# Expert weights split during the attention, normalised rows made by GpSimd, and the keys' bias added by a matmul

## The diff under test

Four things change. The expert weights leave the row stage: each of the 32 heads loads one quarter of an expert, 128x512, into one tile, and GpSimd splits it in three operations between two of the head's masks. The normalisation of the rows and the second part of the split rows go from VectorE to GpSimd; means and reciprocal deviations of a chunk of four tiles get two buffers. The keys' bias is no longer added in both evacuations: a matmul of a two-row tile of ones against the bias in two f16 parts adds it in PSUM. With that, ScalarE's four 128x128 key evacuations become one of 128x512, and VectorE's four too.

```diff
 # gpsimd, one step of the row stage
-                at = ahead_tile(i, p, 0, more)
-                if at:
-                    ...
-                    pool.wait_ge(s[f"stage_in{tl % 2}"], ...)
-                    g.tensor_tensor(hi, w, ws_col[:].to_broadcast([P, E]), ALU.mult)
-                    lnk(g.tensor_tensor(w, w, ws_col[:].to_broadcast([P, E]), ALU.mult))
-                    g.tensor_tensor(lo, w, hi, ALU.subtract).then_inc(s["stage_free"], 1)
+                at = ahead_tile(i, p, ROWS_AHEAD, more)
+                if at:
+                    n, u, tl, ii = at
+                    if tl == 0:
+                        pool.wait_ge(s["rs4_done"], count(ii * B + u + 1))
+                    pool.wait_ge(s["xr_done"], count(n - CT + 1))
+                    pool.sem_inc(s["row_from"], 1)
+                    g.tensor_scalar(xn[:, tl, :], x_in[u][:, tl, :], mv[:, u, tl, 0:1], rs4[:, u, tl:tl + 1],
+                                    ALU.subtract, ALU.mult).then_inc(s["xn_done"], 1)
+                    pool.wait_ge(s["xh_done"], count(n + 1))
+                    g.tensor_tensor(x16[:, tl, 1], xn[:, tl], x16[:, tl, 0], ALU.subtract).then_inc(s["xl_done"], 1)
                 at = ahead_tile(i, p, QUERIES_AHEAD, more)      # then xr, as before
 # gpsimd, in the attention
+        SPLIT = (13, 14, 15)
+            def split(it, kk):
+                u, k = divmod(kk, NU)
+                n = it * 2 + u
+                hi, lo = (w[:, ds(n, 1), :].rearrange("p n o -> p (n o)") for w in (w_hi_v, w_lo_v))
+                if k == SPLIT[0]:
+                    pool.wait_ge(s["stage_in"], count((n + 1) * 16))
+                    g.tensor_tensor(hi, stage, ws_col[:].to_broadcast([P, E]), ALU.mult)
+                if k == SPLIT[1]:
+                    g.tensor_tensor(stage, stage, ws_col[:].to_broadcast([P, E]), ALU.mult).then_inc(s["scaled"], 1)
+                if k == SPLIT[2]:
+                    pool.wait_ge(s["scaled"], count(n + 1))
+                    g.tensor_tensor(lo, stage, hi, ALU.subtract).then_inc(s["stage_free"], 1)
 # sync: the load goes from each row step to each head
-                    sp.dma_start(stage[tl % 2], ew_v[:, ds(ii * B + u, 1), tl, :]...)
+                sp.wait_ge(s["stage_free"], count(sh))
+                sp.dma_start(stage, ew_v[:, ds(sh, 1), :].rearrange("p n o -> p (n o)")).then_inc(s["stage_in"], 16)
                 max_row(sh, u, 3)
 # scalar
-                    for k in range(KB):
-                        last = a.activation(k_hi[:, k, tl * P:(tl + 1) * P], PS[:, 5, k * P:(k + 1) * P], ACT.Identity,
-                                            bias=bk[:, k:k + 1])
+                    a.activation(k_hi[:, :, tl * P:(tl + 1) * P], PS[:, 5, :].rearrange("p (k c) -> p k c", k=KB),
+                                 ACT.Copy).then_inc(s["kh_done"], 1)
 # vector
-                    v.tensor_scalar(xn[:, tl, :], x_in[u][:, tl, :], mv[:, tl, 0:1], rs4[:, tl:tl + 1],
-                                    ALU.subtract, ALU.mult).then_inc(s["xn_done"], 1)
-                    v.tensor_tensor(x16[:, tl, 1], xn[:, tl], x16[:, tl, 0], ALU.subtract).then_inc(s["xl_done"], 1)
+                    v.reciprocal(rs4[:, u, :], sd4[:]).then_inc(s["rs4_done"], 1)     # once per chunk
-                    for k in range(KB):
-                        last = v.scalar_tensor_tensor(out=k_lo[:, k, c], in0=PS[:, 5, k * P:(k + 1) * P], scalar=bk[:, k:k + 1],
-                                                      in1=k_hi[:, k, c], op0=ALU.add, op1=ALU.subtract)
+                    v.tensor_tensor(k_lo[:, :, c], PS[:, 5, :].rearrange("p (k c) -> p k c", k=KB), k_hi[:, :, c],
+                                    ALU.subtract).then_inc(s["kl_done"], 1)
 # tensor
                     for k in range(KB):
-                        last = t.matmul(PS[:, 5, k * P:(k + 1) * P], bdk[:, k, :], xrT[tl % 2][:, k, :], start=True, stop=True)
+                        t.matmul(PS[:, 5, k * P:(k + 1) * P], bdk[:, k, :], xrT[tl % 2][:, k, :], start=True, stop=False)
+                        last = t.matmul(PS[:, 5, k * P:(k + 1) * P], bk_hl[0:HD + 1, k * P:(k + 1) * P], ones2[0:HD + 1, :],
+                                        start=False, stop=True)
 # setup: the bias as a row, in two parts
-            for k in range(KB):
-                c = slice(P * k, P * (k + 1))
-                t.matmul(PS[:, 4, HK * k:HK * (k + 1)], wuk[:, c], b_t[:, HK * k:HK * (k + 1)], start=True, stop=True)
+            t.matmul(PS[:, 4, :], ones, bwuk, start=True, stop=True)
+            link(v.tensor_copy(bk_hl[0:HD + 1, :], PS[0:HD + 1, 4, :]))
+            link(v.tensor_tensor(bk_hl[HD:HD + 1, :], PS[HD:HD + 1, 4, :], bk_hl[HD:HD + 1, :], ALU.subtract))
+            link(v.memset(ones2[:], 0.0))
+            for r in (0, HD):
+                v.memset(ones2[r:r + 1, :], 1.0)
```

More of the change, by code:

```diff
@@ L72, in layer_kernel @@
         ident16 = sb("ident16", [P, P], f16)
-        bk = sb("bk", [P, KB], f32)
+        ones2 = sb("ones2", [HD + 1, P], f16)
         gw_hl = sb("gw_hl", [P, KB, 2, NE], f16)
@@ L115, in layer_kernel @@
         bwuv = t0(H * HD)
+        bwuk = t0(H * HD)
         ones = t0(P)
@@ L126, in layer_kernel @@
         q_hi, q_lo, k_hi, k_lo = (tA(KB * CH, f16).rearrange("p (k s) -> p k s", k=KB) for _ in range(4))
+        bk_hl = tA(E, f16)
         v_st = [tA(CT * H * V1).rearrange("p (h t f) -> p h t f", t=CT, h=H) for _ in range(2)]
-        stage = [tA(E) for _ in range(2)]
         tA = carve(arena1)
@@ L136, in layer_kernel @@
         prod = tA(E)
-        tA(E + 2 * P + 64)
+        tA(2 * E + 2 * P + 64)
         bdq_hl, bdg_hl = (tA(2 * KB * P, f16).rearrange("p (z k c) -> p z k c", z=2, k=KB) for _ in range(2))
@@ L141, in layer_kernel @@
         stats = sb("stats", [P, CT, 6], f32)
-        mv = sb("mv", [P, CT, 2], f32)
+        mv = sb("mv", [P, 2, CT, 2], f32)
         sd4 = sb("sd4", [P, CT], f32)
-        rs4 = sb("rs4", [P, CT], f32)
+        rs4 = sb("rs4", [P, 2, CT], f32)
         lg = sb("lg", [P, CT, NE], f32)
@@ L193, in layer_kernel @@
             "wot_ps wot_done comb_ps comb_hi comb_done gates_done dve0 "
-            "bd_done x_in0 x_in1 stage_in0 stage_in1 stage_free pool_link mv_done sd4_done xn_done xh_done xl_done tp_ps "
-            "xt_done y_ps q_ps g_ps prod_done var_done sd_done rs_done xr_done tr2_ps xrt_done qh_done ql_done "
+            "bd_done x_in0 x_in1 stage_in scaled stage_free pool_link mv_done sd4_done rs4_done xn_done xh_done xl_done tp_ps "
+            "row_from aggr_at xt_done y_ps q_ps g_ps prod_done var_done sd_done rs_done xr_done tr2_ps xrt_done qh_done ql_done "
             "k_ps kh_done kl_done vv_ps v_done lg_done dve_rows dve_gates x_out0 x_out1 q_out0 q_out1 k_out0 k_out1 v_out0 v_out1 "
@@ L243, in layer_kernel @@
         xn_v = xn_dram.rearrange("(b g p) d -> b p g d", b=B, p=P)
-        ew_v = expert_w.rearrange("e (k p) o -> p e k o", p=P)
+        ew_v = expert_w.rearrange("e (k p) o -> p (e k) o", p=P)
+        w_hi_v = w_hi[:, :, :].rearrange("p e (k o) -> p (e k) o", k=KB)
+        w_lo_v = w_lo[:, :, :].rearrange("p e (k o) -> p (e k) o", k=KB)
+        stage = x_g0[:, :].bitcast(f32)
+        assert NE * KB == BH
         out_v = out.rearrange("b (t p) d -> b t p d", p=P)
@@ L361, in step @@
             def step(i, p, more):
-                at = ahead_tile(i, p, 1, more)
-                if at:
[L365 to L368, removed]
                 at = ahead_tile(i, p, ROWS_AHEAD - 1, more)
@@ L426, in head_moves @@
                         max_row(sh + 1, 1 - u, c)
-            sp.wait_ge(s["stage_free"], count(NT))
             load_head(0, 0)
@@ L496, in _ @@
                             pattern=[[-1, P]], channel_multiplier=1).then_inc(s["consts"], 1)
-            base = _n[0]
             def step(i, p, more):
-                at = ahead_tile(i, p, 0, more)
+                at = ahead_tile(i, p, ROWS_AHEAD, more)
                 if at:
                     n, u, tl, ii = at
[L504 to L508, removed]
-                    g.tensor_tensor(hi, w, ws_col[:].to_broadcast([P, E]), ALU.mult)
-                    lnk(g.tensor_tensor(w, w, ws_col[:].to_broadcast([P, E]), ALU.mult))
-                    g.tensor_tensor(lo, w, hi, ALU.subtract).then_inc(s["stage_free"], 1)
-                    assert cnt[0] == 1
+                    if tl == 0:
[6 more added lines that the diff above has]
+                    g.tensor_tensor(x16[:, tl, 1], xn[:, tl], x16[:, tl, 0], ALU.subtract).then_inc(s["xl_done"], 1)
                 at = ahead_tile(i, p, QUERIES_AHEAD, more)
@@ L557, in norm @@
                                 whole[:, :, 0:HD], rden[:].to_broadcast([P, CT, HD]), ALU.mult).then_inc(s["norm_done"], 1)
+            def split(it, kk):
[10 more added lines that the diff above has]
+                    g.tensor_tensor(lo, stage, hi, ALU.subtract).then_inc(s["stage_free"], 1)
             def heads(it, more, span, ids_from):
```

(44 more changed lines are left out.)

## The program it belongs to

```python
def attention(x, Wq, Wdkv, Wuk, Wuv, ln_g, ln_b, Wo_h, Wo, bo):
    xh = x.reshape(Bx, Sx, H, HD).transpose(0, 2, 1, 3)
    c = jnp.einsum('bhsd,hld->bhsl', xh, Wdkv)
    c = (c - c.mean(-1)) * rsqrt(c.var(-1) + 1e-05) * ln_g + ln_b
    absorbed = jnp.einsum('hij,hlj->hil', Wq, Wuk)
    q_lat = jnp.einsum('bhsd,hdl->bhsl', xh, absorbed)
    scores = jnp.einsum('bhsl,bhtl->bhst', q_lat, c) / sqrt(L)
    w = softmax(where(causal, scores, -inf))
    v = jnp.einsum('bhsl,hld->bhsd', c, Wuv)
    oh = jnp.einsum('bhst,bhtd->bhsd', w, v)
    oh = jnp.einsum('bhsd,hed->bhse', oh, Wo_h)
    return oh.transpose(0, 2, 1, 3).reshape(Bx, Sx, Ex) @ Wo.T + bo

def experts(x, gate_w, gate_b, expert_w, expert_b):
    _, top_idx = top_k(x @ gate_w + gate_b, 2)
    all_out = relu(einsum('nsd,edo->nseo', x, expert_w) + expert_b)
    return mean of the two chosen all_out

xn = layernorm(x)
x = x + attention(xn, ...) + experts(xn, ...)
```

## The kernel as it stood

| what | value |
|---|---|
| time, median of 3 | 1796.59 us |
| the profiled execution: time, span | 1796.26 us, 1794.5 us |
| busy: TensorE, VectorE, ScalarE, GpSimd (whole span) | 1612.2, 1207.5, 988.2, 583.3 us |
| granted TensorE clock, 0 to 50 / 50 to 284 / 300 to 1414 us | 0.82 / 0.91 / 0.99 |
| 50 to 284 us (row stage): TensorE, VectorE, ScalarE, GpSimd busy | 160.59, 192.60, 141.41, 141.28 us |
| 300 to 1414 us (attention): TensorE, VectorE, ScalarE, GpSimd busy | 1096.65, 798.02, 712.17, 274.17 us |
| DMA share in the row stage, in the attention | 0.66, 0.11 |

### Profiler output for the unedited kernel

One profiled execution on the slowest core, in us unless ns is written; L12 is line 12 of the kernel. 1 busy time (PEld: TensorE's weight loads), 2 busy tenths in 40 slices (PEclk: granted clock), 3 DMA queues, 4 the chain that ended last, 5 costly groups with the idle time before them and its releaser, 6 DMA issues.

```text
span 1794.5 us, 46170 instructions
## 1 busy us (share of the span) xinstructions
PE 1612.2 (90%) x13286; PEld 918.8 (51%) x13287; DVE 1207.5 (67%) x2682; ACT 988.2 (55%) x1884; POOL 583.3 (33%) x972
## 2 busy tenths in 40 slices
PE   4666674999999999999999999999999899998776
PEld 2566672555555555555555555555555355554332
DVE  3888887677777777777777777777777144444555
ACT  2565661666666666666666666666666433333332
POOL 1456662675211111121121112111112333333554
PEclk8899985999999999999999999999999899999999
DMA  5376854110110010010010011001000255555776
GB/s 144 125 239 203 261 169 137 26 25 24 41 31 24 24 48 24 24 47 24 24 46 24 24 31 40 24 24 47 24 24 24 66 174 170 175 172 154 230 229 221
DMA packets 126985, 160.87 MB, mean 90 GB/s; under 512 B 28352, under 2 KB 77504, under 8 KB 126816
## 3 DMA queue, kind: packets, MB, share of 16 engines
q1 hardware_dynamic: 108336, 121.15, 22.0%
q0 software_dynamic: 12992, 35.77, 7.2%
q10 hardware_dynamic: 5616, 3.45, 0.6%
HBM read 99.03 MB, written 61.15 MB: 89 GB/s over the span
## 4 chain that ended last, share of the span: by engine, by line
PE 74%; DVE 10%; DMA 5%; issue 4%; ACT 4%; POOL 1%; ACTq 1%; DVEq 1%; SPq 0%; POOLq 0%
PE PS L1209 28%; PE PS L1156 26%; PE PS L1259 11%; DMA arena<-expert_rows,cur 4%; PE PS L1221 3%; DVE pm L967 3%; PE PS L1242 2%; ACT arena L671 1%; ACT arena L683 1%; PE PS L1127 1%; DVE arena L1030 1%; PE PS L1104 1%; DVE arena L841 1%; PE PS L1110 1%; DMA eb_bc<-in_expert_b 1%
## 5 line engine op out<-in xcount | busy, mean ns | idle before, releaser
L967 DVE TENSOR_REDUCE pm<-PS 128x1 f32<-128x512 f32 (+3 forms) x1280 | 731.8, 602 | 277.5 <-PE PS L1156 268.9
L712 ACT ACTIVATE arena<-PS 128x512 f32<-128x512 f32 (+1 forms) x1152 | 607.4, 574 | 255.7 <-PE PS L1156 252.1
L1156 PE MATMUL PS<-arena 96*64 96x512 f16 (+7 forms) x5120 | 721.7, 354 | 28.5 <-DVE PS L960 14.8
L1209 PE MATMUL PS<-arena 128*33 128x512 f32 (+3 forms) x2560 | 659.2, 531 | 0.0
L1156 PEld LDWEIGHTS PS<-arena 96*64 96x64 f16 (+1 forms) x5120 | 352.8, 110 | 353.1 <-issue 141.7
L541 POOL TENSOR_SCALAR_AFFINE_SELECT arena<-arena 128x256 f32<-128x256 f32 (+1 forms) x256 | 111.0, 434 | 392.8 <-ACT arena L712 389.2
L1209 PEld LDWEIGHTS PS<-arena 128*33 128x33 f32 x2560 | 173.1, 111 | 82.5 <-POOL arena L541 0.7
L1156 PE MATMUL PS<-later,deny 128*64 128x128 f16 x1024 | 174.6, 222 | 0.0
L1259 PE MATMUL PS<-w_hi,arena 128*128 x576 | 172.9, 382 | 0.3 <-issue 0.3
L729 ACT ACTIVATE arena<-PS 128x1024 f16<-128x1024 f32 x72 | 73.8, 1024 | 151.5 <-PE PS L1242 151.5
L1007 DVE SCALAR_TENSOR_TENSOR arena<-PS,eb_bc 128x512 f32<-128x512 f32 x72 | 49.8, 691 | 127.9 <-PE PS L1259 127.9
(11 more groups left out here) (172 smaller groups left out, 1643.2 us busy)
## 6 DMA issues: line engine op xcount, KB each, us to landing
expert_rows<-arena SPq DMA_DIRECT2D x72, 256.0 KB, 2.0
arena<-q_pieces SPq DMA_DIRECT2D x96, 128.0 KB
arena<-k_pieces SPq DMA_DIRECT2D x96, 128.0 KB
v_rows<-arena SPq DMA_DIRECT2D x8, 1056.0 KB, 6.9
arena<-v_rows SPq DMA_DIRECT2D x32, 264.0 KB
arena<-in_x SPq DMA_DIRECT2D x8, 1024.0 KB, 7.1
xn_rows<-arena SPq DMA_DIRECT2D x16, 512.0 KB, 4.8
arena<-in_expert_w SPq DMA_DIRECT2D x32, 256.0 KB, 3.9
```

The costliest lines, as they stand in the source:

```text
L712: a.activation(probs[kk % 4][:, a_ * CH:a_ * CH + w], PS[:, s2_bank(k, x), 0:w], ACT.Exp, scale=SCALE).then_inc(s["exp_done"], 1)
L967: v.reduce_max(pm[:, c, r, p:p + 1], PS[:, S1_BANK[n], 0:w], AX).then_inc(s["s1_done"], 1)
L1156: last = t.matmul(PS[h:h + P // 2, bank, cols], lhsT[:, h:h + P // 2], rhs, start=start, stop=stop)
L1209: last = t.matmul(PS[rows_, 6 + c % 2, CH - wds[a]:CH], v_sb[pu % 2][:, j + a, :], probs[pk % 4][:, a * off:a * off + wds[a]], start=p_ in ...
```

## Timing with the edit

Change in run time: +0.96%.

The changed kernel took 1817.99 us (median of 10 runs, 1803.92 to 1819.72) against 1796.95 us (12 runs) for the kernel before: a ratio of 1.0096, 95% interval 1.0071 to 1.0121. It is slower. The profiled execution took 1810.2 us with a span of 1808.5 us, 14.0 us above the span before, so what follows explains 14 of the 21 us by rows. The runs of the changed kernel spread with their mean granted TensorE clock, from 1803.92 us at 0.968 to 1819.72 us at 0.958.

What follows compares the result with a forecast made beforehand. A loop, no full engine, paces the row stage: four tiles fall from 27.70 to 25.6 us, seven times, saving 14; stage end saves 7; bias matmuls and setup cost 1 to 2. Sum 19 saved from 1794.5: 1777 us, range 1768 to 1788.

Steps and rivals of the forecast that it cites:

- a loop and no full engine: Stage making queries, keys and values: no engine is full, a loop sets the pace, 27.70 us per four tiles before.
- its fixed terms: Row-stage loop: 1.60 us copy to GpSimd's scaling, 1.05 for the scaling, 2.49 less 0.5 for ScalarE's evacuations.
- hand-overs: Row-stage loop: some 0.3 us per tile added for hand-overs, within 6.0 us per tile.
- the forecast's 25.3: Row stage: four tiles take about 25.3 us before clock loss, at 6.0 per tile, 7.1 where the means come in.
- The gates: Row stage: gates, about 2.9 us, made the loop wait for VectorE before; they leave the loop after the change.
- VectorE's saved work: Row stage: VectorE, 193 us busy before, sheds some 2 us per tile, which only removes waits.
- the normalisation, "about 1.05": Row-stage loop on GpSimd: normalisation follows the scaling and takes about 1.05 us, estimated as the scaling's own.
- a dear normalisation (2.5 us): GpSimd's normalisation with two column operands takes 2.5 us, not 1.05, over 28 tiles: 1818 us at worst; slower 0.05.
- the bias matmuls and one more setup product: Keys' bias matmuls and one more setup product cost 1 to 2 us in all.
- the granted clock: Row stage: some clock loss takes four tiles from about 25.3 to 25.6 us.
- The stage's end: Row stage's end: GpSimd's 5.05 us wait for expert weights and their split before the last scaling go, saving 7 us.
- The attention, counted as nothing: Attention: TensorE holds it, busy 98%; three GpSimd operations per head fit idle stretches of 3 to 6 us, costing nothing.

## Looking back

### Why the prediction was wrong

**The main cause.** The row stage is a loop of steps, one per tile, and the change left it with two loops that each hold a step more than a microsecond above the shortest step before, 5.34 us. GpSimd's normalisation with two column operands takes 2.08 us and stands in the loop over GpSimd: 6.70 us per step. The keys' bias matmuls, placed between the key products, lengthen TensorE's part by 1.31 us per tile: 6.60 us per step with nothing else in it. Four tiles that took 27.70 us before took 29.79 after the change; over the whole stage the average step went from 6.93 to 7.25 us. As either loop alone holds the steps, mending one showed little: with the normalisation cut to 1.04 us alone (a multiplication that leaves out the mean) the kernel took 1811.8 us, without the bias matmuls alone 1795.7, with both 1764.7, against 1818.0 for the changed kernel and 1796.9 for the one before. Gains of 6 and 22 us alone became 53 together (4, 10 and 40 us from the shortest run of one kernel to the shortest of the other).

**What held.** That a loop and no full engine sets the pace in this stage; that the loop runs over copy, deviation, scaling, normalisation and evacuations; and its fixed terms. The forecast had 1.60 + 1.05 + normalisation + about 2.0 us, and an ordinary step of the changed kernel shows 1.59 + 1.03 + 2.10 + 1.99 = 6.71; the 0.3 us that the forecast added for hand-overs did not show. With the normalisation at 1.04 us and no bias matmuls, four tiles took 24.0 to 24.7 us, below the forecast's 25.3 (its own steps, three of 6.0 and one of 7.1, add up to 25.1). The gates did leave the loop: the steps that hold them took 8.0 to 9.6 us before and 6.7 after. VectorE's saved work (193 to 123 us in the stage) did not by itself shorten the stage, as forecast.

**The first term that was mis-sized: the normalisation, "about 1.05", estimated as the scaling's own.** It took 2.08. The scaling reads two tensors, the normalisation one tensor and two columns; the forecast took equal size for equal cost. With one column and one operation it still took 1.56 us. The Trainium skill (GPSIMD Engine Reference, Engine selection) says that operations with two inputs are about twice as slow on GpSimd as on VectorE and those with one input run at roughly line rate. This case's traces disagree for one tensor with columns: 2.08 and 1.56 us against 1.05 for two tensors, and 0.62 on average for the same normalisation back on VectorE. The forecast named a dear normalisation (2.5 us) as the way to a slower kernel, up to 1818 us, at 5%. The operation went that way, but that mechanism alone was not enough: cutting it alone gave back 6 us. At the forecast's price, 28 tiles times the 1.03 us too much are 29 us, so 1806 us; that the median came out at the named 1818 us is chance.

**The second term that was mis-sized, and the larger one: the bias matmuls and one more setup product, "1 to 2 us" in all.** They were counted as a sum of four short matmuls, once, and not as a term of TensorE's loop, tile by tile. From the first key product to the first value product went from 0.98 to 2.29 us. Left out, they gave back 22 us even with GpSimd's 2.08 us in place; with the normalisation and the second part of the rows put back on VectorE but the bias matmuls kept, the kernel took 1802.2 us, still slower than before (ratio 1.0034, interval 1.0023 to 1.0045). Not the four matmuls as such are dear: behind the key products, into another bank, the same four took 0.41 us of a tile, and the kernel 1772.5 us, against 1811.8 with them between the key products and adding to each (the normalisation at 1.04 us in both). Whether the alternation or the adding to what was just written costs the rest is open.

**The third: the granted clock, for which the forecast allowed 0.3 us per four tiles.** It fell in some steps of nearly all these kernels, and what that costs depends on which loop holds the step. Steps of the kernel before, and one without the bias matmuls (start and end, then length, busy times of TensorE, its weight loads, VectorE, ScalarE, GpSimd, granted clock, DMA share, GB/s):

```profile
154.80:160.15 5.35, 4.23 (x60) 4.22 (x60) 4.70 (x13) 4.41 (x11) 1.87 (x2) 1.00 0.97 286
168.18:174.87 6.69, 5.58 (x60) 5.57 (x60) 5.76 (x14) 4.47 (x12) 4.83 (x4) 0.74 0.18 49
```
```profile
202.42:209.19 6.77, 5.68 (x59) 5.67 (x60) 3.45 (x7) 3.75 (x9) 4.26 (x3) 0.75 0.00 0
```

In the kernel before a step at 0.74 to 0.75 took 6.6 to 6.9 us, against 5.35 at 1.00; in the two shown TensorE's busy time and the step both differ by 1.3 us. In the changed kernel the clock fell mainly in the first step of each chunk of four tiles: six of them took from 8.59 us at 1.00 to 10.41 at 0.74, 57.7 us in all. With the bias matmuls left out those six took 50.0 us, all at 1.00; there the clock fell in ordinary steps, and as the loop over GpSimd holds these, they took 6.77 us at 0.75 against 6.70 at 1.00. With both parts mended it stayed at 1.00 from 102 to 235 us, so part of that kernel's gain is probably clock; how much was not separated.

**Smaller terms.** The stage's end was to give 7 us: from the last turned row to the first attention matmul it gave 2.6, and 6.6 with the bias matmuls left out, so the term was right and the bias matmuls took it back. The attention, counted as nothing, cost 2.8 us in the profiled run: 0.6 in each of its first three heads and about 1 before; later heads took 34.37 us as before. The stage's start, counted within the 1 to 2 us, lost 4.4 us up to the first turned row; with the rows back on VectorE it lost 2.1, so about half goes with the normalisations on GpSimd, and where the rest lies was not tried.

### What to carry to other kernels

Where engines pass each tile around, list every loop with its sum before moving work; a new term must be added to each loop it enters, and two loops of nearly equal length hide each other, so that an undo of one part alone says little about it: the square of both single edits and the two together is what tells. An operation moved to another engine is costed by a row of the same kind of instruction on that engine, not by one of the same size. Small matmuls put between others to add to them are to be priced by such a sequence, not by their own length.

### What the runs showed of the hardware

- GpSimd, 128x512 f32, multiplying in the row stage of the changed kernel and its variants: two tensors 1.04 to 1.05 us, one tensor with one column and one operation 1.56, with two columns and two operations 2.08.
- Four f16 matmuls with 33 rows, each behind one of four f32 products on TensorE and adding to it, lengthened the block by 1.31 us; behind all the products, and not adding to them, four took 0.41.
- The granted clock of TensorE fell in some of the chunk's first steps and not in others, and the wait before the key products (for ScalarE's evacuation of the scaled rows) does not tell which. In the changed kernel the clock of the step was 1.00 after a wait of 1.65 us in one (from 124.03 us) and 0.83 after 1.43 us in another (from 152.73 us); with the bias matmuls left out it was 1.00 after 1.62 us (from 180.66 us). 1.00 is the level of 2.4 GHz, 0.50 that of 1.2 GHz. In the step from 152.73 us it fell while TensorE was busy without a gap, 2.06 of 2.06 us, and the value products then took 2.07 us instead of 1.16:

```profile
156.94:159.00 2.06, 2.06 (x11) 1.47 (x11) 1.04 (x2) 0.00 (x0) 2.05 (x1) 1.00 1.03 298
159.30:161.20 1.90, 1.90 (x10) 1.83 (x10) 0.88 (x2) 1.48 (x3) 1.16 (x1) 0.50 1.09 329
```

What makes the clock fall in one step and not in another was not tried.
